# Root products in 64-column halves, phases and sines for two tiles at a time, and new places for weight preparation

## Chip, core and metric

The kernel runs on one core of a Trainium2 chip. The metric is the device time of one execution in microseconds. The core's engines run side by side and meet at semaphores: TensorE multiplies matrices into PSUM, VectorE, ScalarE and GpSimd (POOL) work elementwise, and SyncE (SP) issues the DMAs.

## What is computed

A block takes x of 64 sequences, 128 heads, 64 states and 2 parts. It makes tokens from it with a diagonal state-space kernel of length 1024, puts a class token in front, adds a long convolution of the normalized rows, whose kernel comes from a second state-space model, and adds a feed-forward layer with a gated low-rank part. Cut to what matters:

```python
K = 2 * einsum('chn,hnl->chl', x * C0, exp(dtA[:, :, None] * arange(1024))).real   # tokens
h = concat([cls_tok, K], axis=1)                         # 64 x 129 x 1024
g = 2 / step * (1 - Omega) / (1 + Omega)                 # at 1024 roots of unity
k00, k01, k10, k11 = (sum(v / (g[:, None] - Lambda)) for v in four_products)
taps = ifft(2 / (1 + Omega) * (k00 - k01 * k10 / (1 + k11))).real
n = layernorm(h);  h = h + causal_conv(n, taps) + D * n
n = layernorm(h);  gate = sparsemax(n @ W_router.T + b_router)
h = h + n @ W_base.T + b_base + (lora(n) weighted by gate)
```

## The kernel before

A tile holds 128 rows: two heads by 64 sequences. There are 64 such tiles, and tile 0 is the class token alone. Rows are 1024 long and lie in eight blocks of 128 columns. Most products are made of three products of rounded parts: high by high, high by low, low by high (`three`, lines 459 to 463). So almost every operand is first split into a high part (ScalarE) and a low part (VectorE or GpSimd).

**Preparation.** VectorE, GpSimd and ScalarE make exponentials, the denominators of the Cauchy sums and the weights' means. TensorE then makes the *root products* (lines 516 to 527): the 1024 roots lie in two halves of 512, one on partitions 0 to 63 and one on 64 to 127, with the 64 poles on the partitions and the roots along the row. For each of eight values of q two products take 64 rows by 128 columns of `inv_re` and `inv_im` as weights and 8 columns of `z` as the moving operand. The first four q use the lower partitions, the last four the upper ones; all write all 128 partitions of one bank, so a semaphore (`s4_half`) separates the halves. From the sums VectorE makes the taps (lines 1078 to 1120), which pass through DRAM (`kpad`) and come back as Toeplitz blocks `t_rev`, `t_hi`, `t_lo`.

**Weights.** `W_base` comes in eight chunks of 128 rows. For each, ScalarE finds the mean (`mean_w`), centres it (`centre_w`), TensorE turns it in eight transposes (`turn_w`, line 505), ScalarE rounds the high part (`high_w`, line 656) and VectorE makes the low part (`low_w`, line 1132). Chunks 0 to 3 lie in the preparation, 4 and 5 in step 0, 6 and 7 in step 1 on TensorE.

**Steps.** Each engine has its own `step(t)`, written out by hand for t = 0 to 4 and for the last five, and a hardware loop between. In step t TensorE does the convolution of tile t (`triangle` for each of two banks, sums of blocks, and a correction u), then the low-rank columns and the first third of the feed-forward of tile t - 1 (`feed_forward(..., 0)`), then the tokens of tile t + 1 (`h1T`), then the other two thirds, with the transpose of the gated low-rank part (`hwT`, line 631) in the last one, and the low-rank output (`o_mm`). Beside it VectorE finds mean and variance, centres and adds the residual (`residual`, line 1229), gates, makes low parts, the *phases* of tile t + 3 (`phases`, lines 1146 to 1156: eight small operations, each behind the one before), and the products of tile t + 2. ScalarE copies the transposed tokens to `h1` (line 767), splits `g` (`high_g`, line 720), takes `u_y` out of PSUM (line 780), cuts `h2` into halves for a transposing DMA (line 787), takes the new tokens (`take_h1`) and makes sines of phases (`waves`, line 664). GpSimd makes powers from the sines (`make_powers`), `q`, the sum `g` (`make_g`, line 912), its low part (`low_g`, line 924), `h_bias` (line 968), u, the low part of h2, and the reciprocal deviations (`rstd1`, line 954, `rstd2`).

Each engine works its instructions in the order written; a wait at the head holds all that stand behind it. The calls that the change moves, as they stand before:

- VectorE, ahead of step 0 (lines 1296 to 1315): low_w(0..2), phases(1), low_w(3), t_lo, t_first, products(1), phases(2), t_sum_lo, statistics of the class row, low_w(4). In step 0: both centrings, u added and subtracted, residual, low_h1(1), low_w(5), centre_low_rank, products(2), statistics of h2, low_w(6), low_w(7), phases(3). Phases(4) is in step 1.
- ScalarE, ahead of step 0: t_hi, waves(1), centre_w(6 and 7), neg_cum, high_q(1), high_w(4), t_sum_hi, high_g(1), waves(2), lb_hi. In step 0: x_to_psum(2), u_y, take_h1(1), high_w(5), h2_t, h2_hi, the class tile's high low-rank part, high_u(1), high_w(6), high_w(7), part_h1(1), high_q(2). In step 1: h1, high_g(2), waves(3), x_to_psum(3), u_y and so on.
- GpSimd, ahead of step 0: turns_low(1), the planes, turns_low(2), powers(1), q(1), g(1), low_q(1), low_g(1). In step 0: rstd1, powers(2), q(2), turns_low(3), h_bias, u, low_u, low_h2, the class tile's low low-rank part, g(2), rstd2, low_q(2), low_g(2), powers(3).
- TensorE in step 0: triangle 0, turn_w(4), sums of blocks, triangle 1, block products, u, h1T, turn_w(5), h2 transposes. In step 1: triangle 0, turn_w(6), turn_w(7), triangle 1, block products, u, feed_forward and so on.

Of the kernel before, what the change touches and what calls it, by code (L numbers as in the profile page):

```python
# [50 lines left out]
def shape_tables():  # L51
# [20 lines left out]
    half = np.repeat(half.reshape(2, P, 2, NB // 2).transpose(0, 2, 1, 3).reshape(2, 2, L // 2), N, axis=1)  # L72
# [50 lines left out]
def build(nc, a, out, dbg=None):  # L123
    with ExitStack() as ctx:
# [10 lines left out]
        with nc.sbuf_tensor("early", [P, 7, L], F32) as early:  # L135
# [7 lines left out]
        ones_r = sb("ones_r", [P, P], F32R)  # L143
# [15 lines left out]
        turn_f, turn_l, turn_k = (sb(n, [P, TH, PW]) for n in ("turn_f", "turn_l", "turn_k"))  # L159
        angle, wave = sb("angle", [P, 2, TH, PW]), sb("wave", [P, 2, TH, PW])  # L160
# [25 lines left out]
        zero_row = sb("zero_row", [1, P])  # L186
# [11 lines left out]
                 "s4_re s4_d s4_sq s4_v s4_half s4_sum s4_at s4_b s4_k s4_kt s4_ktc cum_in cum_mm cum_done "  # L198
# [72 lines left out]
        def heads(t):  # L271
            return bass.ds(TH * (t - 1), TH)
# [96 lines left out]
        def _(sp):  # L369
# [21 lines left out]
            sp.dma_start(raw(kpad, 0, [[P, 1], [1, P]]), zero_row[:, :]).then_inc(S["k_out"], 16)  # L391
# [100 lines left out]
        w_turned = tuple({"a": p_a[:, :], "b": p_b[:, :], "f": p_f[:, 0:1024]}[bank] for bank in "afbafffb")  # L492
        W_BEFORE = {3: 0, 5: 4, 6: 5}
# [3 lines left out]
        def _(pe):  # L497
# [52 lines left out]
            def step(t, par, turn):  # L550
# [3 lines left out]
                if cur:  # L554
# [23 lines left out]
                    if n == 1:  # L578
                        pe.wait_ge(S["w_hi_s"], NB)
                        pe.wait_ge(S["w_lo_s"], NB)  # L580
# [4 lines left out]
                    last.then_inc(S["y_mm"], 1)  # L585
# [753 lines left out]
```

## Time and profile before

| | us |
|---|---|
| median of 3 runs (lowest, highest) | 1466.88 (1466.84, 1467.01) |
| the profiled execution's own time | 1466.73 |
| span of its trace | 1465.0 |
| busy: TensorE products, weight loads | 1428.0 (97%), 1382.8 (94%) |
| busy: VectorE, ScalarE, GpSimd | 1064.3 (73%), 976.5 (67%), 1087.8 (74%) |
| chain that ended last: TensorE, VectorE, ScalarE | 91%, 5%, 2% of the span |

The span runs from the first to the last instruction; the execution's own time lies 1.7 us above it. The shares are means over the whole span. The page's strip of 40 slices has TensorE at 4, 7 and 8 tenths in the first three and at 9 or more until the last. A matmul's end is modelled, so starts are the safer readings.

### The profile page before, as it was taken

What the parts mean: (1) busy time and instruction counts of PE and PEld (TensorE: products, weight loads), DVE (VectorE), ACT (ScalarE), POOL (GpSimd) and SP (SyncE); (2) the same over time, 40 slices, a digit from 0 to 9 for tenths busy, and PEclk for the clock granted to TensorE, in tenths of its full rate; (3) what the DMA queues carried; (4) which work ended last, traced back from release to release, by engine and by line L of the source; (5) the groups of instructions that cost most, each with busy time, mean ns of one, the idle gap of its engine ahead of it and who ended that gap; (6) DMA issues with size and microseconds to landing.
All of it is one profiled execution on the core that took longest, in us unless ns stands there. A gap on an engine that the chain in (4) does not pass through costs nothing.

```text
span 1465.0 us, 25996 instructions
## 1 busy us (share of the span) xinstructions
PE 1428.0 (97%) x8455; PEld 1382.8 (94%) x8455; DVE 1064.3 (73%) x2417; ACT 976.5 (67%) x966; POOL 1087.8 (74%) x1277
## 2 busy tenths in 40 slices
PE   4789999999999999999999999999999999999998
PEld 4689999999999999999999999999999999999998
DVE  7988777777777777777777776777777777777753
ACT  7668766766676676667667667666766766676661
POOL 5787778778777877877777787787778778777851
PEclk7899999999999999999999999999999999999999
DMA  5123332333333333333333323333332333333331
GB/s 220 37 58 80 82 81 71 93 75 79 79 75 79 78 89 79 76 81 75 79 79 85 83 69 88 75 79 79 80 81 72 93 75 79 79 75 79 72 87 44
DMA packets 288985, 117.95 MB, mean 81 GB/s; under 512 B 269945, under 2 KB 278658, under 8 KB 288962
## 3 DMA queue, kind: packets, MB, share of 16 engines
q1 hardware_dynamic: 288962, 117.67, 32.6%
q8 instruction: 12, 0.20, 0.1%
q14 instruction: 11, 0.09, 0.0%
HBM read 16.71 MB, written 33.82 MB: 34 GB/s over the span
## 4 chain that ended last, share of the span: by engine, by line
PE 91%; DVE 5%; ACT 2%; issue 1%; DMA 0%; POOL 0%; DVEq 0%; POOLq 0%; SPq 0%
PE p_f L461 20%; PE p_f L462 20%; PE p_f L463 20%; PE p_a L461 6%; PE p_a L462 6%; PE p_a L463 6%; PE p_b L461 3%; PE p_b L463 3%; PE p_b L462 3%; PE p_a L485 2%; PE p_b L631 0%; DVE h_halves L337 0%; DVE wa_lo L1132 0%; ACT h_t L787 0%; ACT h L767 0%
## 5 line engine op out<-in xcount | busy, mean ns | idle before, releaser
L461 PE MATMUL p_f<-wa_hi,h_hi 128*128 128x386 f32 (+1 forms) x1560 | 536.0, 344 | 2.0 <-issue 1.8
L462 PE MATMUL p_f<-wa_lo,h_hi 128*128 128x386 f32 (+1 forms) x1560 | 530.0, 340 | 0.0
L463 PE MATMUL p_f<-wa_hi,h_lo 128*128 128x386 f32 (+1 forms) x1560 | 529.3, 339 | 0.0
L461 PEld LDWEIGHTS p_f<-wa_hi,h_hi 128*128 128x128 f32 x1560 | 295.1, 189 | 7.9 <-issue 2.1
L462 PEld LDWEIGHTS p_f<-wa_lo,h_hi 128*128 128x128 f32 x1560 | 294.7, 189 | 3.1
L463 PEld LDWEIGHTS p_f<-wa_hi,h_lo 128*128 128x128 f32 x1560 | 293.7, 188 | 0.0
L1161 DVE BATCH_NORM_STATS2 st<-h 128x6 f32<-128x512 f32 x260 | 167.3, 686 | 118.6 <-ACT h L767 112.0
L787 ACT ACTIVATE h_t<-h 128x2048 uint16<-128x2048 uint16 x64 | 122.4, 1913 | 162.2 <-DVE h L1229 162.2
L912 POOL TENSOR_TENSOR g_a<-g_a,g_b 128x1024 f32<-128x1024 f32 x64 | 154.6, 2416 | 57.8 <-DVE g_b L1176 57.8
L931 POOL TENSOR_TENSOR h_lo<-h_t,h_hi 128x1024 fp32r<-128x1024 f32 x65 | 156.5, 2407 | 13.6 <-ACT h_hi L818 13.6
L767 ACT ACTIVATE h<-h_turned 128x2048 uint16<-128x2048 uint16 x64 | 163.5, 2554 | 3.6 <-DMA h_turned<-h_halves 3.6
L815 ACT ACTIVATE h_t<-h_turned 128x2048 uint16<-128x2048 uint16 x64 | 162.9, 2546 | 0.0
L968 POOL TENSOR_TENSOR h_bias<-h,biases 128x1024 f32<-128x1024 f32 x65 | 156.5, 2408 | 6.3 <-DVE h L1229 6.3
L886 POOL TENSOR_TENSOR power<-wave,size 128x128 f32<-128x128 f32 x64 | 29.7, 464 | 176.7 <-ACT wave L664 176.7
L924 POOL TENSOR_TENSOR g_lo<-g_a,g_hi 128x1024 fp32r<-128x1024 f32 x64 | 153.9, 2404 | 3.1 <-ACT g_hi L720 3.1
L1223 DVE SCALAR_TENSOR_TENSOR p_a<-neg_cum,mv,p_a 128x512 f32<-128x512 f32 x130 | 97.6, 755 | 67.7 <-PE p_b L463 60.0
L461 PE MATMUL p_a<-t_hi,h_hi 128*128 128x512 f32 (+2 forms) x390 | 137.3, 352 | 2.1 <-ACT h_t L793 1.7
L462 PE MATMUL p_a<-t_lo,h_hi 128*128 128x512 f32 (+2 forms) x390 | 131.7, 338 | 0.0
L463 PE MATMUL p_a<-t_hi,h_lo 128*128 128x512 f32 (+2 forms) x390 | 131.2, 336 | 0.0
L1210 DVE TENSOR_TENSOR h_lo<-p_b,h_hi 128x1024 fp32r<-128x1024 f32 x64 | 78.4, 1225 | 64.3 <-ACT h_hi L725 63.6
L734 ACT ACTIVATE h_halves<-h_t 128x2048 uint16<-128x2048 uint16 x64 | 121.4, 1896 | 0.0
L780 ACT ACTIVATE u_y<-p_b 128x256 f32<-128x256 f32 x65 | 24.8, 382 | 138.6 <-PE p_b L463 138.5
(220 smaller groups left out, 3143.6 us busy)
## 6 DMA issues: line engine op xcount, KB each, us to landing
out<-res SPq DMA_DIRECT2D x129, 256.0 KB, 3.0
x_in<-in_x SPq DMA_DIRECT2D x64, 128.0 KB, 2.1
early<-in_w_base SPq DMA_DIRECT2D x4, 512.0 KB, 9.2
h_bias<-in_w_base SPq DMA_DIRECT2D x2, 512.0 KB, 5.9
res<-in_w_base SPq DMA_DIRECT2D x2, 512.0 KB, 8.0
h_turned<-h_halves SPq DMA_TRANSPOSE x64, 3.7
h_turned<-h_t SPq DMA_TRANSPOSE x64, 3.7
biases<-in_biases SPq DMA_DIRECT2D x1, 552.0 KB, 11.3
```

Of the source, the lines that this page charges most:

```text
L461: pe.matmul(o, x_hi, y_hi, start=start, stop=False)
L462: pe.matmul(o, x_hi, y_lo, start=False, stop=False)
L463: return pe.matmul(o, x_lo, y_hi, start=False, stop=stop)
L734: act.activation(h1_halves[:, :, :], halves_of(flat_t(h1_t)), ACT.Copy).then_inc(S["h1cut"], 1)
L767: act.activation(halves_of(h1[:, :]), h1_turned[:, :, :].rearrange("p (r k) c -> p r (k c)", r=2), ACT.Copy)\
L787: act.activation(h2_halves.rearrange("p (r l) -> p r l", r=2), halves_of(h2[:, :]), ACT.Copy).then_inc(S["h2cut"], 1)
L815: act.activation(halves_of(flat_t(h2_t)), h2_turned[:, :, :].rearrange("p (r k) c -> p r (k c)", r=2), ACT.Copy)\
L912: pool.tensor_tensor(flat(g_a), flat(g_a), flat(g_b), ALU.add).then_inc(S["g_done"], 1)
L924: pool.tensor_tensor(flat(g_lo), flat(g_a), flat(g_hi).bitcast(F32), ALU.subtract).then_inc(S["g_split"], 1)
L931: pool.tensor_tensor(h2_lo[:, par, :, :], h2_t[:, :, :], h2_hi[:, par, :, :].bitcast(F32), ALU.subtract)\
L968: pool.tensor_tensor(h2_bias[:, par, :], h2[:, :], bias, ALU.add).then_inc(S["h2b"], 1)
L1161: ins = dve.bn_stats(st[:, s, half, :], src[:, 512 * half:512 * half + 512])
```

## The change

1. The root products become 32: for each q both halves of partitions, each with 64 columns of weights, and each writing its own half of the output partitions. The semaphore between the halves goes, and the host lays the half angles out in the natural order.
2. The buffers of phases, sines and low turns hold two tiles. `phases(1, 2)`, `waves(1, 2)`, `turns_low(1, 2)` work for tiles 1 and 2 at once, and `(3, 2)` for tiles 3 and 4; from tile 5 on all is as before. The powers of each tile are still made one by one.
3. Chunks 4 and 5 are turned later in step 0 (4 behind u, 5 behind the h2 transposes). In step 1 chunk 7 is turned behind triangle 1; chunks 6 and 7 change banks.
4. The class tile's low-rank part is centred between the two centrings of step 0, its high part comes ahead of u_y on ScalarE, and its low part comes first behind rstd1 on GpSimd.
5. On ScalarE lb_hi stands ahead of high_g(1), high_g(2) ahead of the copy of h1, and part_h1(1) ahead of high_w(6). On GpSimd powers(2) stand ahead of g(1), and q(2) and the low turns behind the low part of h2.
6. `zero_row` becomes the first row of `q_a`, and an unused tile goes.

```diff
-                half, nth = divmod(q, NB // 2)
-                rows = slice(half * N, half * N + N)
-                o = p_s[:, NB * q:NB * q + NB].rearrange("p (j r) -> p j r", r=2)
-                if q == NB // 2:
-                    last.then_inc(S["s4_half"], 1)
-                    pe.wait_ge(S["s4_half"], 1)
-                pe.matmul(o, inv_re[rows, nth::NB // 2], z[rows, :, 1:3], start=True, stop=False)
-                last = pe.matmul(o, inv_im[rows, nth::NB // 2], z[rows, :, 0:2], start=False, stop=True)
+                for half in range(2):
+                    rows = slice(half * N, half * N + N)
+                    o = p_s[rows, NB * q:NB * q + NB].rearrange("p (j r) -> p j r", r=2)
+                    pe.matmul(o, inv_re[rows, q::NB], z[rows, :, 1:3], start=True, stop=False)
+                    last = pe.matmul(o, inv_im[rows, q::NB], z[rows, :, 0:2], start=False, stop=True)
...
@@ TensorE, step
                     if n == 0:
-                        turn_w(4)
                         pe.wait_ge(S["cum_done"], 1)
                         sums_of_blocks(pe)
                     if n == 1:
                         turn_w(6)
+                    triangle(pe, 1, True, False)
+                    if n == 1:
                         turn_w(7)
-                    triangle(pe, 1, True, False)
...
+                if n == 0:
+                    turn_w(4)
                 if n == 1:
+                    pe.wait_ge(S["w_hi_s"], NB)
+                    pe.wait_ge(S["w_lo_s"], NB)
                     pe.wait_ge(S["ar_done"], 1)
...
                 if n == 0:
-                    turn_w(5)
                     pe.wait_ge(S["h2_s"], 2)
...
+                    turn_w(5)
@@ ScalarE, ahead of the steps and in step
-            waves(1)
+            waves(1, 2)
...
-            high_w(4)
...
-            high_g(1)
-            waves(2)
             act.wait_ge(S["ld_lora"], 16)
             act.activation(lb_hi[:, :], lora_b, ACT.Copy).then_inc(S["lb_hi_s"], 1)
+            high_g(1)
...
+                if n == 1:
+                    high_g(2)
                 if cur and feed:
                     act.wait_ge(S["h1turn"], 16 * t)
...
-                    waves(3)
+                    waves(3, 2)
...
+                if n == 0:
+                    act.wait_ge(S["ar_cent"], 1)
+                    act.activation(wa_hi[:, :, 0:AR], ar_raw, ACT.Copy).then_inc(S["ar_hi_s"], 1)
                 if cur:
                     act.wait_ge(S["y_mm"], 2 * t + 2)
...
+                if n == 0:
+                    high_w(4)
@@ GpSimd, step and ahead of the steps
                 if n == 0:
-                    make_powers(2, 0)
-                if more:
+                    pool.wait_ge(S["ar_hi_s"], 1)
+                    pool.tensor_tensor(wa_lo[:, :, 0:AR], ar_raw, wa_hi[:, :, 0:AR].bitcast(F32), ALU.subtract).then_inc(S["ar_done"], 1)
+                if n == 1:
+                    make_powers(3, 1)
+                if more and n != 0:
                     make_q(t + 2, par)
...
                 if nxt:
                     make_u(t + 1)
+                    if n == 0:
+                        low_h2(0, 0)
                     low_u(t + 1)
                 if n == 0:
...
+                    make_q(2, 0)
+                    pool.wait_ge(S["angles"], 2)
+                    turns_low(3, 2)
                     make_g(2)
+                    low_q(2)
                     make_rstd2(0, 0)
-                    low_q(2)
                     low_g(2)
...
             make_powers(1, 1)
             make_q(1, 1)
+            make_powers(2, 0, 1)
             make_g(1)
@@ VectorE, phases, step and ahead of the steps
+                n, hs = TH * tiles, heads(t, tiles)
+                f, k, low = (buf[:, 0:n, :] for buf in (turn_f, turn_k, turn_l))
+                then(dve.tensor_tensor(f, bcast(planes_t[:, 1, hs], 2, PW), bcast(powers[:, 0:PW], 1, n), mul))
...
                     centre(0)
+                    if n == 0:
+                        centre_low_rank()
                     centre(1)
...
                     if n == 0:
+                        low_w(4)
                         low_h1(1, p_b)
+                        products(2, 0)
                         low_w(5)
-                        centre_low_rank()
-                        products(2, 0)
...
-                if n is None or n < TILES - 2:
+                if n == 0:
+                    phases(3, 2)
+                elif n is None or 1 < n < TILES - 2:
                     phases(t + 3)
...
-            phases(1)
+            phases(1, 2)
...
-            own.start()
-            phases(2)
-            dve.wait_ge(S["t_sum_hi_s"], 1)
-            dve.tensor_tensor(t_sum_lo[:, :], p_b[:, 0:5 * P], t_sum_hi[:, :].bitcast(F32), sub).then_inc(S["t_sum_done"], 1)
             dve.wait_ge(S["ld_cls"], 16)
             stats(h1, 0)
             aggregate(0, mv1, "mvar1")
-            low_w(4)
+            dve.wait_ge(S["t_sum_hi_s"], 1)
+            dve.tensor_tensor(t_sum_lo[:, :], p_b[:, 0:5 * P], t_sum_hi[:, :].bitcast(F32), sub).then_inc(S["t_sum_done"], 1)
```

## Rows read from the trace of the kernel before

**Rows 1.** Busy time by stretch: us, PE, PEld, DVE, ACT, POOL, granted clock, DMA.

```profile
60.00:70.00 10.00, 8.07 (x58) 7.41 (x58) 9.07 (x11) 9.27 (x10) 7.25 (x7) 1.00 0.01 2
...
79.40:82.60 3.20, 3.00 (x7) 2.45 (x8) 1.62 (x4) 0.00 (x0) 2.96 (x9) 0.50 0.00 0
...
200.00:1400.00 1200.00, 1200.00 (x7167) 1168.35 (x7166) 872.03 (x2009) 806.26 (x784) 918.33 (x1059) 1.00 0.33 79
```

**Rows 2.** TensorE's timeline, root products: start, us, line, tiles, shape, count, idle before.

```profile
20.18 0.63 PE L525 MATMUL p_f<-h_t,h 64*128 64x8 f32 x2 [1.50 <-DVEq L1069]
...
23.46 0.61 PE L526 MATMUL p_f<-h_t,h 64*128 64x8 f32 x2
24.13 0.63 PE L525 MATMUL p_f<-h_t,h 64*128 64x8 f32 x2
...
27.42 0.61 PE L526 MATMUL p_f<-h_t,h 64*128 64x8 f32 x2
```

**Rows 3.** VectorE's timeline, from the end of the roots to step 1; columns as above.

```profile
28.12 0.39 DVE L333 TENSOR_TENSOR h_t<-p_f,h_t 128x16 f32<-128x16 f32 x2 [5.01 <-PE p_f L526]
...
46.72 1.22 DVE L1176 TENSOR_TENSOR g_a<-p_x,uw 128x1024 f32<-128x1024 f32 x1
...
48.98 0.22 DVE L1146 TENSOR_TENSOR turn_f<-planes_t,powers 128x64 f32<-128x64 f32 x1
49.23 2.35 DVE L1147 TENSOR_TENSOR turn_f<-turn_f,powers 128x64 f32<-128x64 f32 x1
...
53.42 0.82 DVE L1309 TENSOR_TENSOR t_sum_lo<-p_b,t_sum_hi 128x640 fp32r<-128x640 f32 x1
...
58.79 1.40 DVE L1229 SCALAR_TENSOR_TENSOR h<-p_a,rstd,h 128x512 f32<-128x512 f32 x2
...
81.57 1.41 DVE L1229 SCALAR_TENSOR_TENSOR h<-p_a,rstd,h 128x512 f32<-128x512 f32 x2 [1.57 <-POOL rstd L954]
```

**Rows 4.** TensorE's timeline, 46 to 93 us, starts of its stages.

```profile
46.90 0.47 PE L461 MATMUL p_a<-t_hi,h_hi 128*128 128x512 f32 x1 [0.43 <-DVE t_first L1304]
...
48.78 1.04 PE L505 MATMUL p_f<-ident,early 128*128 128x128 f32 x8
...
54.39 0.36 PE L461 MATMUL p_a<-t_sum_hi,h_hi 128*128 128x256 f32 x1 [0.62 <-DVE t_sum_lo L1309]
...
57.24 0.50 PE L461 MATMUL p_b<-g_hi,q_hi 128*128 128x512 f32 x1 [0.47 <-ACT u_y L780]
...
63.03 0.47 PE L461 MATMUL p_a<-t_hi,h_hi 128*128 128x512 f32 x1 [1.69 <-ACT h_t L793]
...
71.81 0.44 PE L461 MATMUL p_f<-wa_hi,h_hi 128*128 128x386 f32 x1 [0.21 <-POOL wa_lo L977]
...
79.60 0.77 PE L461 MATMUL p_b<-g_hi,q_hi 128*128 128x512 f32 x1 [3.27 <-issue]
...
88.33 0.30 PE L631 MATMUL p_b<-ident,hw 128*128 128x128 f32 x1 [0.28 <-DVE h_lo L1210]
...
92.02 0.38 PE L461 MATMUL p_f<-lb_hi,hw_hi 128*128 128x250 f32 x1 [0.22 <-DVE hw_lo L1287]
```

**Rows 5.** Groups of weight loads before 45 us: shape, count, busy, mean ns, idle before.

```profile
L505 PEld LDWEIGHTS p_b<-ident,res 128*128 128x128 f32 x8 | 1.6, 224 | 0.0
...
L533 PEld LDWEIGHTS p_f<-ident,h_t 128*8 128x8 f32 x1 | 0.1, 83 | 1.3 <-DVEq L1116 1.3
```

**Rows 6.** GpSimd's timeline, its sums over g and low parts of g.

```profile
49.14 2.35 POOL L912 TENSOR_TENSOR g_a<-g_a,g_b 128x1024 f32<-128x1024 f32 x1 [0.57 <-DVE g_b L1176]
...
53.74 2.39 POOL L924 TENSOR_TENSOR g_lo<-g_a,g_hi 128x1024 fp32r<-128x1024 f32 x1 [1.56 <-ACT g_hi L720]
...
71.72 2.40 POOL L912 TENSOR_TENSOR g_a<-g_a,g_b 128x1024 f32<-128x1024 f32 x1
...
77.15 2.35 POOL L924 TENSOR_TENSOR g_lo<-g_a,g_hi 128x1024 fp32r<-128x1024 f32 x1 [1.55 <-ACT g_hi L720]
```

**Rows 7.** ScalarE's timeline, the high part of g of tile 2.

```profile
76.05 1.03 ACT L720 ACTIVATE g_hi<-g_a 128x1024 fp32r<-128x1024 f32 x1
```

More of the change, by code:

```diff
@@ L71, in shape_tables @@
     small = np.concatenate([half[0].reshape(P, NB), half[1].reshape(P, NB), twiddle.reshape(P, NB * 2 * NB), sign, mask, earlier], 1)
-    half = np.repeat(half.reshape(2, P, 2, NB // 2).transpose(0, 2, 1, 3).reshape(2, 2, L // 2), N, axis=1)
+    half = np.repeat(half.reshape(2, 2, L // 2), N, axis=1)
     return {
@@ L185, in build @@
         w_mean = sb("w_mean", [P, NB])
-        zero_row = sb("zero_row", [1, P])
+        zero_row = q_a[0:1, 0, :]
         kpad = nc.dram_tensor("kpad", [1, P + L], F32, kind="Internal").ap()
@@ L269, in build, with heads @@
         x_tiles = a["x"].rearrange("p t k h c -> p t (k h c)")
-        def heads(t):
-            return bass.ds(TH * (t - 1), TH)
+        def heads(t, tiles=1):
+            return bass.ds(TH * (t - 1), TH * tiles)
         def flat(t):
@@ L491, in build @@
         p_s = p_f[:, 1024:1536]
-        w_turned = tuple({"a": p_a[:, :], "b": p_b[:, :], "f": p_f[:, 0:1024]}[bank] for bank in "afbafffb")
-        W_BEFORE = {3: 0, 5: 4, 6: 5}
+        w_turned = tuple({"a": p_a[:, :], "b": p_b[:, :], "f": p_f[:, 0:1024]}[bank] for bank in "afbaffbf")
+        W_BEFORE = {3: 0, 5: 4, 7: 5}
         @block.tensor
@@ L657, in high_w, with waves @@
                     .then_inc(S["w_hi_s"], 1)
-            def waves(t):
-                act.wait_ge(S["angles"], t)
+            def waves(t, tiles=1):
+                n = TH * tiles
+                act.wait_ge(S["angles"], t + tiles - 1)
                 if not (isinstance(t, int) and t == 1):
                     act.wait_ge(S["power_done"], t - 1)
-                act.activation(wave[:, :, :, :], angle[:, :, :, :], ACT.Sin, scale=TWO_PI).then_inc(S["waves"], 1)
+                act.activation(wave[:, :, 0:n, :], angle[:, :, 0:n, :], ACT.Sin, scale=TWO_PI).then_inc(S["waves"], tiles)
             def high_u(t):
@@ L768, in step @@
                         .then_inc(S["h1_sb"], 1)
-                if nxt and feed:
+                if nxt and (n is None or n >= 2):
                     high_g(t + 1)
                 if n == 1:
-                    waves(3)
+                    waves(3, 2)
                 if more:
@@ L790, in step @@
                     if n == 0:
-                        high_w(5)
                         act.wait_ge(S["h2_tr"], 1)
@@ L796, in step @@
                         act.activation(h2_hi[:, par, :, :], h2_t[:, :, :], ACT.Copy).then_inc(S["h2hi"], 1)
-                        act.wait_ge(S["ar_cent"], 1)
-                        act.activation(wa_hi[:, :, 0:AR], ar_raw, ACT.Copy).then_inc(S["ar_hi_s"], 1)
+                        high_w(5)
                     high_u(t + 1)
+                    part_h1(t + 1)
                     if n == 0:
@@ L802, in step @@
                         high_w(7)
-                    part_h1(t + 1)
                 if feed:
@@ L833, in make_u @@
             def make_u(t):
-                if not (isinstance(t, int) and (t == 0 or t >= TILES)):
+                if isinstance(t, int) and t == 1:
+                    pool.wait_ge(S["q_done"], 1)
+                elif not (isinstance(t, int) and (t == 0 or t >= TILES)):
                     pool.wait_ge(S["q_done"], t + 1)
@@ L874, in _, with turns_low, make_powers @@
             own = step_chain(pool, "g_step")
-            def turns_low(t):
-                pool.tensor_tensor(turn_l[:, :, :], bcast(planes_t[:, 2, heads(t)], 2, PW), bcast(powers[:, 0:PW], 1, TH), ALU.mult)\
-                    .then_inc(S["turn_low"], 1)
-            def make_powers(t, par):
+            def turns_low(t, tiles=1):
+                n = TH * tiles
+                pool.tensor_tensor(turn_l[:, 0:n, :], bcast(planes_t[:, 2, heads(t, tiles)], 2, PW), bcast(powers[:, 0:PW], 1, n), ALU.mult)\
+                    .then_inc(S["turn_low"], tiles)
+            def make_powers(t, par, at=0):
                 pool.wait_ge(S["waves"], t)
@@ L896, in make_q @@
             def make_q(t, par):
-                if isinstance(t, int) and t == 1:
-                    pool.wait_ge(S["u_split"], 1)
+                if isinstance(t, int) and t <= 2:
+                    pool.wait_ge(S["u_split"], t)
                 else:
@@ L987, in step @@
                     low_h2(t, par)
[L989 removed]
+            turns_low(1, 2)
             pool.wait_ge(S["ssm_s"], 2)
@@ L1017, in _ @@
             own.start()
-            pool.wait_ge(S["angles"], 1)
-            turns_low(2)
             pool.wait_ge(S["size_done"], 1)
```

51 lines of the change are left out of this document (22 added, 29 removed).

## The prediction

> **What bounds the kernel now.** I first read the busy time by stretch [rows 1]: from 200 to 1400 us the matmul row of TensorE is full, 1200.00 of 1200.00 us at granted clock 1.00, so nothing that overlaps better can help there, and for steps that run in the loop the diff changes nothing. What is open lies before about 92 us. There I read TensorE's timeline for the places where it stood idle, and then, at each place, the engine that ended the wait. Four things show. (1) The root products fill 20.18 to 28.05 us, 32 records, a pair every 0.47 us, and VectorE waits for them 5.01 us [rows 2, 3]. (2) From 28.12 to 46.80 VectorE works without a pause longer than 0.25 us until the first triangle product can start at 46.90, which waits for VectorE's t_first [rows 3, 4]: this stretch is the path. (3) From 46.90 to 88.33 TensorE is held up repeatedly [rows 4]. Counted from where the next product would have begun (last start plus the usual spacing), the eight waits are 0.8, 0.6, 0.6, 1.9, 0.8, 0.4, 3.4 and 0.4 us, 8.9 in all (the rows' idle figures are smaller by the modelled tail of the last product); after the longest the clock is granted at 0.50 for 3.2 us [rows 1], the level of 1.2 GHz, which costs half of that, 1.5 us. (4) After 88.33 there remain 0.22 and, at 113.89, 0.16 us.
>
> **The roots.** Before, 16 products make 32 weight loads of 64x128; after, 32 products make 64 loads of 64x64, and the wait between the halves goes. That wait is 24.13 less 23.46 less 0.47, 0.2 us [rows 2]. No row has a load of 64 columns. At granted clock 0.50 a load of 8 columns lasts 83 ns and one of 128 lasts 224 [rows 5]. Strictly with the columns, 64 records at half of 0.233 us take 7.5 us, 0.4 less than the 7.9 that stand now. By a straight line between 83 and 224 a load of 64 columns lasts 149, 0.66 of a full one, and 64 records take 9.9 us, 2.0 longer than 7.9. If the two halves, which now have their own rows and own output partitions, ran side by side, 3.95 us, 3.9 shorter. I take the quickest pair of load and product in the trace, eight transposes from 48.78 to 49.65, 0.109 us each [rows 4]: 64 x 0.109 is 7.0 us, **0.9 less**. VectorE, ScalarE (its third weight chunk waits for the transposes behind the roots), the DMAs of the taps and TensorE all hang on the end of the roots, so the whole stretch to 46.90 moves with it.
> The Trainium skill ("TensorEngine Tiling (Array Packing)", section "Tiling Modes", Key Properties) says that different tiles can load weights and multiply in parallel; by that the term would be 3.9 and not 0.9, a rival below. The same page (section "Performance Considerations", Instruction Overhead) advises against cutting a dimension that is already small, as a product has a fixed cost; no row here has such a product, and that speaks for the line through 83 and 224.
>
> **Phases of two tiles at once.** An operation on 64 elements takes 0.22 us and one on 1024 takes 1.22 [rows 3], so 64 more cost 0.067. The eight operations of phases(1, 2) cost **0.5 more**, on the path ahead of 46.90. The doubled sine and low turns cost as little and hide: power_done comes at 47.05, before VectorE is ready to multiply at 47.25. Against this phases(2) goes, 48.98 to 53.42, 4.4 us, of which one operation was held 2.35 us, as long as GpSimd's sum beside it [rows 3, 6].
>
> **Step 0, by hand-offs** (times of before, with the 0.5, not yet the 0.9). Triangle starts 47.4. Chunk 4 (0.87) no longer stands behind it, so the block sums end at 51.6, ScalarE's high part at 52.4 (0.70), VectorE's low part at 53.3 (0.82), and the block products start at 53.4, not 54.39. u's product ends 55.8. Three things eat some of it. On ScalarE the class tile's low-rank copy (1.11) now stands ahead of u_y and waits for VectorE's centring, so u_y, which let h1T begin at 57.24, ends at 56.6 and not earlier. On GpSimd the powers of tile 2 (1.3 us) now stand ahead of make_g(1), so the low parts of g end at 56.7, not 56.13 [rows 6]. So the first h1T products start at 56.8, not 57.24, with chunk 4 in the gap. rstd1 follows the low parts of g at once, 57.5, and VectorE's residual, no longer behind phases(2) and low_w(4), runs 57.6 to 59.0, not 58.79 to 60.19. Then the h2 transposes at 59.1, chunk 5, and the low part of h1 on VectorE at 61.9: step 1's triangle starts 62.0, not 63.03. Chunks 6 and 7 lie between triangles as before, and feed_forward waits for VectorE's low_w(7), whose order is high_w(7) at 68.7, then 1.22: it starts 70.05, not 71.81, and ends 74.4.
>
> **Step 1.** GpSimd runs without a pause from 56.7: rstd1 0.8, class tile's low-rank part 2.5, h_bias 2.4, u 0.7, h2's low part 2.4, u's 0.7, q 2.0, turns 0.4, make_g(2) 2.4, to 70.9, where it ended 74.1 [rows 6]. high_g(2) now stands ahead of the copy of h1 (the transposing DMA, issued behind part_h1 at 65.6 and 3.8 long, is in at 69.5 and waits): 70.95 to 72.0 instead of 76.05 [rows 7], and the low part ends 74.8, not 79.5. But u_y now stands behind waves(3, 2), and that waits for phases(3, 2), which VectorE begins at 69.9. Beside GpSimd's sums these operations are held as in [rows 3]: the first until make_g(2) ends at 70.9, the next for low_q(2), and the last three for low_g(2), to 74.8. I take angles at 75.5, u_y at 76.6 and h1T at **76.7, not 79.60**. TensorE has waited 2.3 us; that row 60 to 70 us stayed at clock 1.00 through its wait of 1.9 [rows 1] makes me take full speed after it. h1T then ends at 78.1 where it ended 82.30.
> Of these 4.2 us the next step takes back nearly half. The copy of h1 ends 74.5, statistics start at 75.4 behind the phases, residual ends 80.6 (82.98; rstd1 no longer comes late, 1.57 us of VectorE's wait), h2cut 82.55, h1's two copies 84.55, its low part 85.9. TensorE, ready for the gate's transpose at 83.5, waits 2.4 us for it and goes on at **86.0, not 88.33: 2.3 less**. Of phases(4), no longer in this step, nothing is left to wait for at 91.8, nor at 113.89, as VectorE and ScalarE then run some 4 us ahead of before: 0.4 less.
>
> **The sum.** 2.3 and 0.4, with the 0.5 paid, are 2.7; with the roots 3.6 us. The profiled execution took 1466.73 us (span 1465.0 and 1.7 around it): 1463.1. The median of the runs is 0.15 above it: **1463.3**. The other moves (lb_hi ahead of high_g, u's low part behind h2's, part_h1 ahead of chunks 6 and 7, the low-rank centring between the two centrings) are in these times; uncovered, lb_hi costs 1.0 us ahead of low_g(1). SP's queue gets the transpose 4.1 us earlier with only a finished load ahead of it. The zero row in q_a adds no instruction: it is sent at 8.4 us, q first written at 47.
>
> **Rivals.** (a) The two halves overlap fully, 3.0 us beyond my term: 1460.3. For it speaks that their rows and outputs are apart, against it that the products are issued four records at a time to one half. (b) The line through 83 and 224 holds, the roots last 9.9 us: 1466.88 - 2.7 + 2.0 = 1466.2, no change that can be told. (c) The clock falls during the wait of 2.4 us ahead of the gate's transpose; the wait of 3.4 at 76.3 was followed by 0.50 for 3.2 us, that of 1.9 by none [rows 1, 4]. What follows is dense, so 1.5 us are lost: 1464.8. (d) The phases of tiles 3 and 4 slip between GpSimd's operations and end by 73: statistics then start at 74.5: 1462.4. (e) **Slower:** a load costs the same whatever its columns. Then 64 records at 0.233 take 14.9 us, 7.0 more: 1466.88 - 2.7 + 7.0 = 1471.2. It turns from faster to slower at 0.165 us a record ((7.9 + 2.7) / 64) and is visibly slower from 0.211. The 83 ns of a load of 8 columns speak against it.
>
> **How the numbers follow.** About 0.2%, 2.9 us, is what a measurement of this kernel can tell from no change: below 1463.95 counts as faster, above 1469.8 as slower. My forecast, 1462.5 to 1464.4, has 44 in 100, of which 35 lie below that bound; (a) has 12, (b) 15, (c) 17, (d) 8, (e) 4. Faster: 35 + 12 + 8 = 55; same: 9 + 15 + 17 = 41; slower 4. The range runs from (a) to (b), 1460.2 to 1466.2.
>
> **What would show it.** Roots: first to last record 7.0 us, 64 loads near 0.11 us apart. Step 0: block products 6.0 us behind the first triangle product (before 7.5). Step 1: second h1T at full clock about 29.3 us behind the first triangle product (before 32.7), gate's transpose 38.6 behind it (41.4). After that no wait of TensorE above 0.2 us. The forecast is wrong if TensorE's clock falls anywhere after 50 us, if a record of the roots takes over 0.13 us, or if the wait ahead of the gate's transpose is gone or above 4 us.

## The result and the profile after

| | before | changed |
|---|---|---|
| median of 10 runs, us | 1466.87 (1466.7 to 1468.4) | 1462.72 (1461.17 to 1464.49) |
| profiled execution, us | 1466.73 | 1461.4 |
| its span, us | 1465.0 | 1459.6 |

The ratio, which is one of means, is 0.9968, 95% interval 0.9958 to 0.9978: faster by 0.32%, 4.7 us. By medians the change gives 4.1 us, where 3.6 was forecast. The total hides two misses of opposite sign, and that it fits is luck: the profiled execution gained 5.3 us, 1.7 more than the sum, and the median lies 1.3 above that execution, where before it lay 0.15 above.

TensorE's timeline of the changed kernel answers to [rows 2, 4]; columns as there.

```profile
20.30 0.42 PE L521 MATMUL p_f<-h_t,h 64*64 64x8 f32 x4 [2.69 <-DVEq L1080]
...
23.93 0.41 PE L522 MATMUL p_f<-h_t,h 64*64 64x8 f32 x4
...
44.52 0.47 PE L460 MATMUL p_a<-t_hi,h_hi 128*128 128x512 f32 x1 [2.49 <-DVE t_first L1320]
...
50.46 0.36 PE L460 MATMUL p_a<-t_sum_hi,h_hi 128*128 128x256 f32 x1
...
59.05 0.47 PE L460 MATMUL p_a<-t_hi,h_hi 128*128 128x512 f32 x1 [0.65 <-DVE h_lo L1222]
...
67.05 0.41 PE L460 MATMUL p_f<-wa_hi,h_hi 128*128 128x386 f32 x1 [0.28 <-issue]
...
73.99 0.79 PE L460 MATMUL p_b<-g_hi,q_hi 128*128 128x512 f32 x1 [2.44 <-ACT u_y L784]
...
83.21 0.30 PE L631 MATMUL p_b<-ident,hw 128*128 128x128 f32 x1 [0.90 <-DVE h_lo L1222]
...
87.94 0.40 PE L460 MATMUL p_a<-t_hi,h_hi 128*128 128x512 f32 x1
```

Each root row now holds four records, and rows start 0.24 us apart: 0.060 us a record, where [rows 2] have two records in 0.47, 0.23 each. The roots last 4.0 us, not 7.9. From the first triangle product (44.52) on, each stage follows by the distance that was forecast: block products 5.94 behind it (forecast 6.0), step 1's triangle 14.53 (14.6), feed_forward 22.53 (22.65), second h1T 29.47 (29.3), gate's transpose 38.69 (38.6).

VectorE's timeline answers to [rows 3].

```profile
24.43 0.39 DVE L332 TENSOR_TENSOR h_t<-p_f,h_t 128x16 f32<-128x16 f32 x2 [1.19 <-PE p_f L522]
...
29.40 1.59 DVE L336 SCALAR_TENSOR_TENSOR h_halves<-h_halves 128x128 f32<-128x128 f32 x3
...
35.22 1.23 DVE L1143 TENSOR_TENSOR wa_lo<-p_a,wa_hi 128x1024 fp32r<-128x1024 f32 x1 [0.23 <-DVE early L336]
...
38.63 0.46 DVE L1158 TENSOR_TENSOR turn_f<-planes_t,powers 128x128 f32<-128x128 f32 x1
...
42.14 1.22 DVE L1143 TENSOR_TENSOR wa_lo<-p_a,wa_hi 128x1024 fp32r<-128x1024 f32 x1
...
66.87 1.27 DVE L1158 TENSOR_TENSOR turn_f<-planes_t,powers 128x128 f32<-128x128 f32 x1
68.18 0.72 DVE L1159 TENSOR_TENSOR turn_f<-turn_f,powers 128x128 f32<-128x128 f32 x1
...
69.84 2.36 DVE L1166 TENSOR_TENSOR angle<-turn_f,turn_l 128x128 f32<-128x128 f32 x1
...
72.78 1.28 DVE L1173 BATCH_NORM_STATS2 st<-h 128x6 f32<-128x512 f32 x2
...
81.84 1.23 DVE L1222 TENSOR_TENSOR h_lo<-p_b,h_hi 128x1024 fp32r<-128x1024 f32 x1
```

The kernel before has, for the rows at 29.40 and 35.22 here and for step 2's triangle (87.94 above):

```profile
33.05 0.95 DVE L337 SCALAR_TENSOR_TENSOR h_halves<-h_halves 128x128 f32<-128x128 f32 x3
...
38.22 1.23 DVE L1132 TENSOR_TENSOR wa_lo<-p_a,wa_hi 128x1024 fp32r<-128x1024 f32 x1 [0.23 <-DVE early L337]
...
93.53 0.39 PE L461 MATMUL p_a<-t_hi,h_hi 128*128 128x512 f32 x1
```

VectorE gets the roots at 24.43, not 28.12, but reaches its first low weight part at 35.22, 10.79 behind, where before it took 10.10 (28.12 to 38.22). Three operations of 128 columns last 1.59 at 29.40; the same three lasted 0.95 before. At 69.84 an operation of 128 columns lasts 2.36.

GpSimd's timeline answers to [rows 6] and shows what stood beside both:

```profile
29.36 0.46 POOL L332 TENSOR_TENSOR h_turned<-size 128x128 f32<-128x128 f32 x1
...
29.90 0.42 POOL L332 TENSOR_TENSOR h_turned<-size,early 128x128 f32<-128x128 f32 x1
...
30.39 0.46 POOL L332 TENSOR_TENSOR size<-h_turned 128x128 f32<-128x128 f32 x1
...
65.60 2.39 POOL L919 TENSOR_TENSOR g_a<-g_a,g_b 128x1024 f32<-128x1024 f32 x1
...
69.60 2.45 POOL L931 TENSOR_TENSOR g_lo<-g_a,g_hi 128x1024 fp32r<-128x1024 f32 x1
```

Busy time by stretch: us, PE, PEld, DVE, ACT, POOL, granted clock, DMA, as in [rows 1].

```profile
74.00:78.00 4.00, 4.00 (x13) 3.42 (x14) 3.79 (x9) 0.11 (x1) 3.31 (x9) 0.63 0.13 33
...
83.20:86.80 3.60, 3.59 (x22) 3.60 (x23) 3.49 (x4) 3.60 (x3) 2.44 (x5) 1.00 0.81 40
...
200.00:1400.00 1200.00, 1200.00 (x7165) 1168.38 (x7164) 872.43 (x2008) 806.28 (x782) 916.98 (x1060) 1.00 0.33 79
...
1440.00:1444.00 4.00, 3.71 (x21) 3.74 (x22) 0.00 (x0) 0.00 (x0) 0.19 (x1) 1.00 0.50 130
```

The loop is as full as before. Behind the wait of 2.44 ahead of the second h1T the granted clock is 0.63 of full speed over 4 us, and the wait ahead of the gate's transpose is 0.90, not the forecast 2.4.

Step by step, in us of the two profiled executions (minus is earlier):

| term | forecast | measured |
|---|---|---|
| roots, at VectorE | -0.9 | -3.69 (28.12 to 24.43) |
| VectorE from the roots to low_w(0) | 0 | +0.69 (10.10 to 10.79) |
| phases(1, 2) | +0.5 | +0.6 (2.9 to 3.5, 38.63 to 42.14) |
| first triangle product | -0.4 | -2.38 (46.90 to 44.52) |
| from it to the gate's transpose | -2.8 | -2.74 (41.43 to 38.69) |
| later waits, to step 2's triangle | -0.4 | -0.47 (93.53 to 87.94 is -5.59 in all) |
| span | -3.6 | -5.4 |
| median over profiled execution | 0.15 | 1.3 |

Steps 2 and 3 last 21.84 us each (before 21.86 and 21.90), and the next ones 21.44 in both kernels. In the last step 0.3 goes back: its wait for h2 is 2.12 us, before 1.80.

### The profile page after: what moved, and what is told of

Same layout as the page of the kernel before. It is cut to its first block, busy times and chain, and to the rows that moved or that the text cites. A ratio compares the mean times of both kernels' runs of the same rounds, so it can differ in the third digit from the quotient of the medians.

```text
span 1459.6 us, 26039 instructions
## 1 busy us (share of the span) xinstructions
PE 1420.9 (97%) x8487; PEld 1377.1 (94%) x8487; DVE 1060.1 (73%) x2401; ACT 976.8 (67%) x964; POOL 1086.7 (74%) x1275
## 4 chain that ended last, share of the span: by engine, by line
PE 92%; DVE 4%; ACT 1%; issue 1%; DMA 1%; POOL 1%; DVEq 0%; SPq 0%; POOLq 0%
PE p_f L460 20%; PE p_f L461 20%; PE p_f L462 20%; PE p_a L460 7%; PE p_a L461 7%; PE p_a L462 7%; PE p_b L460 3%; PE p_b L462 3%; PE p_b L461 3%; PE p_a L484 2%; DVE h_halves L336 0%; PE p_b L631 0%; DVE wa_lo L1143 0%; DVE h_t L332 0%; DMA h_turned<-h_halves 0%
```

## The experiments

Two questions: is the result made of the roots (3.7, less 0.7 behind them) and of the order of steps (2.7) as the table has it, and where do the 1.3 us between profile and median come from? My theory for the second was TensorE's clock behind short waits; the rival, something outside these waits. All times below are medians, with the 95% interval of the ratio to the kernel before on the same chip.

**The changed kernel again (e0),** no edit. 

> The changed kernel itself, for a second profile and more times. Its executions spread over 3.3 us where those of before spread over 0.3 with few exceptions. Theory (clock): the spread is TensorE's clock, granted at half speed for different lengths behind the waits that are left; the time lies between 1461 and 1464.5, the roots take 4.0 us and the first triangle product starts near 44.5 as in the first profile, and whatever time is missing or added lies in stretches with a lower granted clock. Rival (a transfer lands late): the clock is the same by stretch and a wait on a DMA is longer.

1462.72, ratio 0.9965 (0.9951 to 0.9979). Its profiled run took 1463.0 and shows what the one above does not:

```profile
74.00:78.00 4.00, 3.94 (x14) 3.66 (x15) 3.83 (x8) 0.04 (x2) 3.23 (x9) 0.69 0.11 33
...
1440.00:1444.00 4.00, 3.63 (x13) 3.66 (x14) 0.00 (x0) 0.00 (x0) 0.27 (x1) 0.61 0.50 131
...
1441.20:1443.20 2.00, 2.00 (x8) 2.00 (x7) 0.00 (x0) 0.00 (x0) 0.00 (x0) 0.50 0.44 148
```

Same kernel, nearly the same wait in the last step (2.03 against 2.12), but here the clock falls behind it, to 0.50, the level of 1.2 GHz, and the span is 1461.2, not 1459.6: 1.6 us, of which 0.1 lies ahead of that wait. What falls in one run does not in the next.

**Old roots in the changed kernel (e1).** The 16 products of 64x128 with their wait between the halves, all else as changed.

```
-            for q in range(NB):
-                for half in range(2):
-                    rows = slice(half * N, half * N + N)
-                    o = p_s[rows, NB * q:NB * q + NB]...
+                half, nth = divmod(q, NB // 2)
+                rows = slice(half * N, half * N + N)
+                o = p_s[:, NB * q:NB * q + NB]...
+                if q == NB // 2:
+                    last.then_inc(S["s4_half"], 1)
+                    pe.wait_ge(S["s4_half"], 1)
```

> The changed kernel with the 16 root products, the wait between the halves and the host layout of before. Theory (roots on the path): the roots last 7.9 us again instead of 4.0, VectorE's arithmetic behind them gets back the 0.7 us that it lost beside GpSimd's operations, so the first triangle product starts 3.0 us later (47.5) and the time is 1462.7 + 3.0 = 1465.7. Rival (the gain comes from the order of the steps alone and the roots hide behind the weights): within 1 us of 1462.7.

1464.93, ratio 0.9982 (0.9973 to 0.9991). The first triangle starts at 47.79 and the gate's transpose at 86.52, 3.27 and 3.31 later than with the new roots: up to there, what the roots give at the triangle arrives whole. Step 2's triangle is still 3.31 later (91.25). But steps 2 and 3 last 21.44 us here and 21.84 in the changed kernel, so at step 4 the roots are worth 2.5 (134.13 against 131.62), as by the ratios of e0 and e1. What makes that 0.8 is told under e9. VectorE's three operations are short again:

```profile
33.30 0.95 DVE L336 SCALAR_TENSOR_TENSOR h_halves<-h_halves 128x128 f32<-128x128 f32 x3
```

0.95, as before the change, and the stretch from the roots (28.53) to low_w(0) (38.47) takes 9.94. So it is the early start of this stretch that puts it beside GpSimd's products of 128 columns (26.65 to 30.85 in the changed kernel), and 0.69 of the 3.69 us stay there.

**New roots alone (e2),** in the kernel before (its order, phases and weight chunks as they were). 

> The kernel before with the 32 root products as its only change. Theory (roots on the path): the first triangle product starts at 46.9 - 3.7 + 0.7 = 43.9 and all behind it follows, with the waits of steps 0 and 1 as before, the longest 3.3 us: 1466.9 - 3.0 = 1463.9. Rival (later waits take it back, since they depend on GpSimd and not on the roots): 1466 or more.

1465.84, ratio 0.999 (0.9981 to 0.9999), less than I expected.

```profile
44.12 0.48 PE L461 MATMUL p_a<-t_hi,h_hi 128*128 128x512 f32 x1 [1.66 <-DVE t_first L1301]
...
60.25 0.53 PE L461 MATMUL p_a<-t_hi,h_hi 128*128 128x512 f32 x1 [1.69 <-ACT h_t L790]
...
78.33 0.76 PE L461 MATMUL p_b<-g_hi,q_hi 128*128 128x512 f32 x1 [4.54 <-issue]
```

The triangle starts 2.78 earlier than in [rows 4], the second h1T only 1.27: TensorE waits 4.54 us there. Ahead of it ScalarE waits 3.58 us for the transposing DMA, and its high part of g starts 1.27 earlier (74.78 against [rows 7]). In the old order the gain of the roots runs into that copy. The clock also falls in step 1, 0.93 over 46 to 70 us, and how much of the loss is its, this run does not tell apart. By ratios, roots alone give 1.5 us and the order alone 2.6, each to within some 1.3, and both together 5.1, to within some 2.1.

**One half of the roots after the other (e3).** Same 32 products, loops exchanged.

```
-            for q in range(NB):
-                for half in range(2):
+            for half in range(2):
+                for q in range(NB):
```

> The changed kernel with the same 32 root products in another order: all sixteen of the lower half first, then all sixteen of the upper half. Theory (the two halves run side by side when their products alternate): loads of one half follow one another, half as long as full ones, 0.117 us a record, 7.5 us for the roots instead of 4.0; the time is 1462.7 + 2.8 = 1465.5. Rival (a load of 64 columns costs 0.060 us by itself): roots 4.0 us, time 1462.7.

1465.78, ratio 0.9985 (0.9976 to 0.9994).

```profile
20.41 0.40 PE L521 MATMUL p_f<-h_t,h 64*64 64x8 f32 x2 [1.43 <-DVEq L1080]
...
20.67 0.38 PE L522 MATMUL p_f<-h_t,h 64*64 64x8 f32 x2
...
23.79 0.41 PE L521 MATMUL p_f<-h_t,h 64*64 64x8 f32 x4
...
27.42 0.38 PE L522 MATMUL p_f<-h_t,h 64*64 64x8 f32 x2
...
86.20 0.45 PE L631 MATMUL p_b<-ident,hw 128*128 128x128 f32 x1 [2.20 <-DVE h_lo L1222]
```

A row of two records every 0.24 us, 0.120 a record, and 7.3 us in all. Only where the lower half ends and the upper begins does a row hold four. This version has no wait between the halves either, so that wait is not what made the old products slow, and the spacing is the same where the granted clock reads 1.00 (20 to 21 us) and 0.50 (23 to 24). Two things follow. A load of 64 columns costs half of one of 128 (0.23), not the 149 ns of my straight line. And the other half of the price is saved by alternating alone: two products whose rows and output partitions are apart run side by side when neighbours in the queue belong to different halves. The Trainium skill ("TensorEngine Tiling (Array Packing)", section "Tiling Modes", Key Properties) states that tiles execute loads and products in parallel; 0.060 against 0.120 us agrees, with the order of issue as the condition here.

This trace holds one thing more. At the second h1T the clock stays at 1.00, and TensorE then waits 2.20 us for the gate; behind that wait the clock is 0.54 over 3.6 us, and step 2's triangle comes 6.26 us behind the gate's transpose, where the changed kernel has 4.73. So step 2 starts 1.5 us later here by the clock, and not by the roots.

**The last step's wait filled (e4).** Sixteen transposes of the identity into a free part of p_b.

```
+                if n == TILES + 1:
+                    for _ in range(16):
+                        pe.transpose(p_b[:, 512:640], ident, ident)
                 if feed:
                     pe.wait_ge(S["h2hi"], t)
```

> The changed kernel with 16 transposes of the identity into an unused part of PSUM in TensorE's last step, ahead of its wait for the last tile (2.0 us idle near 1438). Nothing of the result is touched. Theory (the spread is the clock, and the wait at the end is one of the places where it falls): the second profile of the changed kernel has the clock at 0.50 behind that wait and is 1.6 us longer there than the first, which stays at 1.00; with 1.75 us of the wait filled the clock stays up in every execution, and the median falls from 1462.7 to about 1461.3, with few runs above 1462. Rival (the spread comes from elsewhere, and filling only delays the last product): median 1462.7 or more.

1461.88, ratio 0.9963 (0.9949 to 0.9976). In the profiled run the clock stays at 1.00 in all these stretches; the gate's transpose:

```profile
83.43 0.30 PE L634 MATMUL p_b<-ident,hw 128*128 128x128 f32 x1 [2.23 <-DVE h_lo L1225]
...
1438.08 1.91 PE L590 MATMUL p_b<-ident 128*128 128x128 f32 x16
...
1440.16 0.41 PE L460 MATMUL p_f<-wa_hi,h_hi 128*128 128x386 f32 x1 [0.17 <-issue]
```

83.43, behind a wait of 2.23, against 83.21 behind 0.90 in the changed kernel, where the clock had fallen at h1T. Counted from the first triangle product the transpose stands at 38.71 here and 38.69 there. So the fall at the second h1T costs nothing: products at half speed use up a wait for VectorE's low part of h1. Without that fall the wait at the gate is longer, and there the clock can fall in its place, as in e3. The fall in the last step has nothing behind it and costs its full 1.5 us. The median fell by 0.8, which the intervals do not separate. The spans say more: their median is 1459.5, where the changed kernel has 1460.95 (e0 1460.9), 1.4 less, about one fall. Some of that is hidden because in four of the five runs the execution's time lies 2.0 to 2.6 above its span, and not 1.7 to 1.9 as nearly everywhere else; no run shows why.

**The same in the kernel before (e8).** 

> The kernel before with sixteen transposes of the identity into a free part of p_b while TensorE waits, in its last step, for the high words of h2. Theory: part of the runs of the kernel before lie 1.5 us above the others because the granted clock falls behind that wait of 1.8 us; then the upper group vanishes here, the median is 1466.3 (1465.8 to 1466.8) against some 1468 for the kernel before on this chip, and the granted clock of the last 10 us is 1.00. Rival: the two groups come from somewhere else (the time around the span, or the clock in the first 90 us); then they are here too, and the median moves by less than 0.4.

1466.98, ratio 0.9994 (0.9985 to 1.0003). Of 15 runs of the kernel before beside it, 12 lie between 1468.2 and 1468.6 and 3 between 1466.8 and 1467.1; with the filler 2 of 11 lie above 1468. Most of the upper group thus goes with that wait, and e0 shows the fall that would make it; no run of that group has a trace. Two runs remain, and the lower group did not move, so 1466.3 was too low. This run's profile holds another point: its clock is 1.00 behind a wait of 3.19 at the second h1T, where before it fell to 0.50 [rows 1], and the gate's transpose still starts at 88.53 behind a wait of 1.76 (before 88.33, 0.28). The 1.5 us that my reading charged to that fall were not on the path there either.

**Sines of tiles 3 and 4 behind u_y (e5).** This takes away the wait of 2.4 ahead of the second h1T.

```
-                if n == 1:
-                    waves(3, 2)
                 if more:
 ...
                     act.activation(u_y[:, :], u_psum, ACT.Copy).then_inc(S["u_out"], 1)
+                if n == 1:
+                    waves(3, 2)
```

> The changed kernel with ScalarE's u_y of step 1 ahead of the double sine. TensorE's longest wait left, 2.4 us ahead of the second h1T, ends on u_y. Theory (VectorE's chain of statistics, residual and low parts sets the gate's transpose, not u_y): the wait ahead of h1T shrinks to about 0.6, the one ahead of the gate's transpose grows by as much, the transpose stays at 83.2 us, and the time stays within 0.7 us of 1462.7, lower if anything. Rival (the longest wait is the one on the path): 1.9 less, 1460.8.

1463.81, ratio 0.9974 (0.9964 to 0.9984): 1.1 slower than the changed kernel, though its longest wait is gone. The intervals overlap, but 14 of the 15 runs of the changed kernel lie below all nine of these, on other chips. h1T starts at 72.00 behind 0.61, and the gate's transpose stays where it was:

```profile
83.05 0.30 PE L631 MATMUL p_b<-ident,hw 128*128 128x128 f32 x1 [4.05 <-DVE h_lo L1222]
...
83.41 0.53 PE L461 MATMUL p_f<-wa_lo,h_hi 128*128 128x386 f32 x1
```

```profile
83.20:86.80 3.60, 3.60 (x13) 3.60 (x13) 3.49 (x4) 3.60 (x3) 2.22 (x5) 0.53 0.84 40
```

All that TensorE won it waits for at the gate, 4.05 us, because VectorE's chain (phases, statistics, residual, low part of h1) sets that time. Behind that wait the clock is 0.53 and a product that is followed after 0.18 us at full speed is followed after 0.32.

**The wait at the gate filled (e9),** e5 with 28 transposes of the identity ahead of it.

```
                     if c == 2 and k == 2:
+                        if n == 1:
+                            for _ in range(28):
+                                pe.transpose(p_x[:, 256:384], ident, ident)
                         pe.wait_ge(S["gated"], t)
```

> The changed kernel with waves(3,2) behind u_y, as in e5, and with 28 transposes of the identity into a free part of p_x ahead of the wait for the gated low-rank product in step 1, which was 4.05 us there. Theory: e5 lost some 1.1 us because TensorE was granted 0.66 of its clock behind that wait; then the granted clock is 1.00 in 84 to 88 us here, the gate's transpose still starts at 83.0 to 83.3, and the median is 1462.6 (1462.0 to 1463.2). Rival: the time went with the sines' later place itself, by products(3) and what follows; then the clock is up and the median stays at 1463.8.

1460.54, ratio 0.995 (0.9937 to 0.9964): 3.3 faster than without the filler, where I expected 1.2.

```profile
79.12 3.22 PE L630 MATMUL p_x<-ident 128*128 128x128 f32 x28
...
83.32 0.30 PE L634 MATMUL p_b<-ident,hw 128*128 128x128 f32 x1 [0.97 <-DVE h_lo L1225]
...
88.05 0.40 PE L460 MATMUL p_a<-t_hi,h_hi 128*128 128x512 f32 x1
...
109.49 0.40 PE L460 MATMUL p_a<-t_hi,h_hi 128*128 128x512 f32 x1
```

Step 2's triangle starts 1.29 earlier than in e5 (89.34), although the gate's transpose is 0.27 later: the clock alone is 1.56, and transposes that compute nothing buy it back. Between the profiled runs lie 1.8 us (1463.78 and 1461.99), to which the last step's wait adds 0.5 (1.80, in e5 2.33; the clock falls behind it in both). Three of the five runs are 1460.35 to 1460.54; the profiled one is not among them, and its clock is 0.57 from 1440 to 1444 us. Without that fall it would be one of the three, by the 1.5 of e0; that is worked out, not shown.

What I had not seen: steps 2 and 3 take 21.44 us each (88.05 to 109.49), but 21.84 in the changed kernel, where VectorE's low part of hw comes late. The early u_y is not the reason, as e1 has 21.44 with u_y where the changed kernel has it. What e9 and e1 share is a quick transposing DMA for step 2's h1. The changed kernel's, e9's and e1's:

```profile
84.62 3.39 SPq L418 DMA_TRANSPOSE h_turned<-h_halves  x1
...
84.72 1.56 SPq L418 DMA_TRANSPOSE h_turned<-h_halves  x1
...
87.94 1.57 SPq L418 DMA_TRANSPOSE h_turned<-h_halves  x1
```

Behind the long one ScalarE's copy of h1 starts at 90.22, not at 88.54 as in e9, and VectorE's statistics follow it (92.81, 91.12). It takes 3.1 to 3.5 us in the changed kernel, e0, e3 to e7, e10 and e11; in each of these one packet of the instruction queue (q8) moves beside it, and in e9, e1 and the kernel before, where it takes 1.6, none does. That this packet holds it up is not shown. E5 has the long one too (3.47), and its 21.44 and 21.49 come from TensorE's late arrival at step 2: of the 1.40 by which that step starts later than in the changed kernel, 0.65 is left at step 4 (132.27 against 131.62).

**GpSimd's low part of g of tile 2 behind the phases (e6).** This frees VectorE's operation of 2.36 us.

```
                     make_rstd2(0, 0)
+                    pool.wait_ge(S["angles"], 4)
                     low_g(2)
```

> The changed kernel with one wait more: GpSimd begins the low part of g of tile 2 only when the phases of tiles 3 and 4 are done, so that this long operation no longer holds VectorE's phases (2.36 us for one of them in the first profile). Theory (held phases delay VectorE's chain): phases end near 70.8 instead of 72.9, the statistics of h1 start when its copy ends, 71.6 instead of 72.8, and the gate's transpose moves from 83.2 to 82.0; the low part of g ends 1.2 later, but u_y gets earlier, so the second h1T starts near 73.3. Time 1462.7 - 1.2 = 1461.5. Rival (the copy of h1 or u sets the chain anyway): transposes at 83.2, 1462.7.

1461.15, ratio 0.9956 (0.9943 to 0.997).

```profile
69.69 0.29 DVE L1167 TENSOR_TENSOR angle<-turn_f,turn_l 128x128 f32<-128x128 f32 x1
...
71.40 1.29 DVE L1174 BATCH_NORM_STATS2 st<-h 128x6 f32<-128x512 f32 x2 [0.76 <-ACT h L768]
```

```profile
70.72 2.37 POOL L931 TENSOR_TENSOR g_lo<-g_a,g_hi 128x1024 fp32r<-128x1024 f32 x1 [1.24 <-DVE angle L1169]
```

The same operation takes 0.29, GpSimd pays 1.24 of idle time, statistics start 1.38 earlier and the gate's transpose at 81.85, 1.36 earlier, close to the 82.0 expected; counted from the first triangle product it is 1.20 (37.49 against 38.69). The held operation was on the path. The median fell by 1.6, with intervals that overlap, so it is the rows that show this. The Trainium skill ("SBUF — State Buffer", section "SBUF: two separate sides") says that VectorE and GpSimd share a port pair that one of them locks for a whole instruction; the 2.36 us, which end just behind GpSimd's low part of g at 72.05, agree.

**Together.** That edit with the filled last step (e7): 

> The two edits together: the low part of g behind the phases, and the wait at the end filled. Theory: both gains add, 1.2 and 1.4, so about 1460.1, the quickest of all; the changed kernel and the one before are both slower. Rival (the clock falls somewhere else as often): the gain of the filling does not show, 1461.5.

1460.28, ratio 0.9951 (0.9937 to 0.9964); its spans are 1458.0 to 1458.7, where that edit without the filler (e6) has 1458.1 to 1460.0. With twelve transposes ahead of the gate's wait as well (e10): 

> The changed kernel with the low words of g of tile 2 held behind the phases and the tail filled (e7), and with twelve transposes of the identity ahead of the wait for the gated product in step 1, 1.69 us long in e7. If the clock falls behind that wait in some runs of e7, the spread of 1.7 us narrows and the median is 1460.0 (1459.7 to 1460.4); if it does not fall there, nothing moves: 1460.3. Gate's transpose at 81.9 to 82.1.

1460.12, ratio 0.9946 (0.9932 to 0.9959), runs from 1459.83 to 1460.34. It is the fastest version here, 2.6 us ahead of the changed kernel by medians; the two intervals (0.9951 to 0.9979 there) still touch. All four edits, with twenty transposes there (e11): 

> The changed kernel with all four edits: low words of g of tile 2 behind the phases, sines of tiles 3 and 4 behind u_y, sixteen transposes of the identity in the tail's wait, twenty ahead of the gated product in step 1. Theory: the last of these sets the gate's transpose by VectorE's chain alone, at 81.8 to 82.2 us as in e6, the waits of 0.4 us in steps 2 and 3 (21.84 us a step against 21.44) are gone as in e9, and the granted clock stays at 1.00: step 3's first product at 108.0 to 108.4, the median 1459.5 (1459.1 to 1459.9). Rival: the two orders meet on the same 1.2 us, and it is no faster than e10: 1460.1 (1459.8 to 1460.4).

1461.14, ratio 0.9954 (0.994 to 0.9968). The rival's mechanism holds: the profiled run (1460.07) starts step 3 at 108.76, e10 at 108.74, so with low_g moved the early u_y brings nothing, as h1T starts at 73.60 (73.58 in e10), when low_g has ended at 73.51. Twenty transposes were too many: the gate's transpose follows them without a wait at 82.60, 0.36 later than in e10. And the transposing DMA is long again (3.19), with step 3 at 21.83. Four of the five runs are 1.0 above the profiled one; no trace shows why, and it stays open.

## Why the prediction was right, and where it was not

**The roots: the step that failed.** "I take the quickest pair of load and product in the trace, eight transposes [...] 0.109 us each: 64 x 0.109 is 7.0 us, 0.9 less" was mis-sized; the roots gave 3.7. Rival (a) was the case, at 12 in 100. Its counter-argument, that four records at a time go to one half, does not hold: it is just this alternation that lets them overlap, and e3, without it, takes 7.3 us, close to my 7.0. A row of transposes in one tile is no bound for products in two. Of the 3.27 that the new roots give at the triangle against the old ones, 2.5 is left at step 4 (e1).

**"The whole stretch to 46.90 moves with it"** failed by 0.7: an engine that starts earlier meets another one's work. VectorE's operations of 128 columns came beside GpSimd's.

**The order of steps held up to the gate.** From the first triangle product to the gate's transpose 38.69 was measured, 38.6 forecast; phases(1, 2) cost 0.6 against 0.5. phases(3, 2) ended 28.3 behind the triangle (28.1 forecast), and in the forecast's pattern: the first operation was held until GpSimd's sum ended (1.27 us), the second beside its low_q(2) (0.72), and the sixth through its low_g(2) (2.36), with the last two behind it. The later waits failed in part. My 0.4 was for two of them, at 91.8 and 113.89; the first went and gave 0.47, the second stayed, with step 2 at 21.84 us against 21.86, where the transposing DMA took 3.39 us (1.56 in e9, whose step 2 lasts 21.44).

**"Makes me take full speed after it"** failed: behind the second h1T's wait the clock fell in two of the traces of the changed kernel (0.63, 0.69), and e4 shows that it does not matter there. By the prediction's own signs, a fall anywhere after 50 us counts against it. The reading of [rows 1, 4] that charged 1.5 us to the fall in the kernel before was wrong for the same reason (e8). That was no term of the sum.

**The median.** "0.15 above" took the old offset, and "no wait of TensorE above 0.2 us" overlooked the last step's wait (2.12, before 1.80), which the diff does not touch. It was followed by 0.50 in one trace of two, at 1.5 us; at the gate a fall costs as much up to step 2 (1.5 in e3, 1.56 between e5 and e9). With that wait filled the median span is 1459.5, against 1460.95 and the 1459.6 of the profiled execution (e4), so this fall can be the whole of the 1.3; the runs are of different chips, and of the changed kernel's slower runs only e0's profiled one has a trace. The kernel before has the same two groups (e8). Its median was 1466.87 here and 1468.24 beside e0, where the same change gives 5.5 by medians: how near a forecast of the median comes hangs on which group is the larger.

So 1463.3 against 1462.72 comes from a gain 1.7 too small and an offset 1.2 too small, and their meeting is luck. Rivals (b), (d) and (e) are out: loads cost by their columns, the phases were held. (c) was right in price (1.56 in e5 against 1.5), but behind waits of 0.90, 0.69 and 2.23 at the gate (changed kernel, e0, e4) the clock stayed at 1.00; behind 4.05 (e5) and behind 2.20 (e3) it fell. So (c) is out for the profiled execution, not for every one.

## What to carry to other kernels

Where small products are bound by their loads, cut them so that neighbours in the queue have different rows and different output partitions, and alternate; then look at what the next engine meets by starting earlier. Count a fall of TensorE's clock only where nothing behind it waits for another engine; where it does count, idle products in the wait can buy it back. An edit that removes a wait can be a loss if the same wait returns, longer, in one place further on (e5).

## What the runs showed of the hardware that was not expected

- Two 64x64 quadrants alternated: 0.060 us a record; the same records one half after the other: 0.120; 64x128 loads: 0.23.
- The granted clock fell or stayed behind equal waits of the same work: behind 2.03 us it fell and behind 2.12 it did not, 3.27 and 3.19 likewise (before and e8), 2.20 and 2.23 too (e3 and e4, at the gate), and 1.69 fell in e2 but not in the kernel before [rows 1, 4]. The length of the wait alone does not decide.
- Short operations of VectorE (0.3 us) are held by GpSimd's of 0.46 as by those of 2.4: three lasted 1.59 and not 0.95.
- The issue of the same transposing DMA lasted 1.6 us in some versions and 3.1 to 3.5 in most others (2.28 in e2), with a packet of the instruction queue beside each long one (told under e9).
